# Narrow blocks' hidden layer in two banks, gelu straight out of PSUM; first transfers on two queues; differential keys in quarters

## The chip, the cores and the metric

The kernel runs on the 8 cores of one Trainium2 chip, two cores for each of 4 sequences. The metric is the time of one execution in microseconds, that of the slowest core. The engines are named as in the profile: PE (TensorE), DVE (VectorE), ACT (ScalarE), POOL (GpSimd), SP (SyncE, which issues the transfers).

## What is computed

The input is 4 sequences of 1024 tokens with 128 features, all fp32. Four parts follow each other, each with a residual and a layer norm behind it:

```python
x = L0_attn_x                                            # (4, 1024, 128)
# part 1: four pre-norm layers, 16 heads of 8, causal softmax attention with ALiBi
for i in range(4):
    x1 = x1 + mha(layer_norm(x1), mask, Wi, bi, Wo, bo)
    h = jax.nn.gelu(layer_norm(x1) @ ffn1_w[i].T + ffn1_b[i], approximate=False)   # 512 hidden
    x1 = x1 + (h @ ffn2_w[i].T + ffn2_b[i])
x = _layernorm(x + layer_norm(x1, final_w, final_b))
# part 2: ternary FFN, 128 -> 512 -> 512 -> 512 -> 128
h = silu(tlin(x, w1)) * tlin(x, w2); h = gelu(tlin(h, h1)); h = gelu(tlin(h, h2))
x = _layernorm(x + tlin(h, w3))
# part 3: differential attention, 8 head pairs, no mask, then a projection
x = _layernorm(x + concat([x1 - lv * x2, x2]) @ Wp.T + bp)
# part 4: 8 experts (128 -> 512 -> 128, tanh gelu), each token takes the one with the highest probability
x = _layernorm(x + out * route_prob_max)
```

## The kernel before

Two cores compute parts 1 and 2 of one sequence in full; in parts 3 and 4 each takes its half of the queries. The 1024 tokens are 8 tiles of 128. In part 1 they form three blocks, `BLOCK_TILES`: block 0 is wide (four tiles), blocks 1 and 2 are narrow (two tiles, 256 columns). A *side* is one block's work between two attentions: turning and projecting the attention's output, norm, `hidden` (128 to 512 features, four matmuls), gelu, `ffn2`, norm, and the next layer's q, k and v. There are 3 sides ahead of the first layer (k = 0, 1, 2 for blocks 0, 1, 2) and 12 behind them, 8 of them narrow. Blocks 1 and 2 share their buffers. A *unit* is the attention of four heads over a block: `score` matmuls into a bank, `maxima` on DVE, `found`, then `split` on POOL, `turn_max` on PE, and `max_rows` (a transfer of the maxima into the query buffer); then `turned` scores, `exp` on ACT, and `values` on PE.

q and k are fp32 split into three bf16 parts. `k_out` (ACT) and `q_out` (DVE) take them from PSUM; `part1` and `part2` are ACT copies, `rest` and `part3` subtractions (DVE for k = 0, POOL otherwise). `load(k, part)` on SP then issues 3, 2 and 1 transfers for q and as many for k for part 0, 1, 2. `part1` of block 2 waits until block 1's transfers have landed.

PSUM has 8 banks: one for the values, 7 lent in turn to all other products. The order on each engine comes from a planner (`Plan`, `make_plan`): every task has a cost, a rank (lower goes first), the tasks that it waits for, and for some a time before which it can't start (`at`). The planner plays this through once, writes down each engine's order and each bank's lodger, and the engines then follow these orders strictly, with semaphore waits. So a task that waits holds up all tasks behind it on its engine. Changed costs change only these orders. `("landed", k)` stands in the plan for the arrival of x: 3.7 us for block 0 and 6.8 for blocks 1 and 2. `table=` marks tasks that need ACT's gelu or exp table; Identity runs under either.

In a narrow side before, `hidden` writes each of four products into a bank of its own, ACT copies each to SBUF with the bias (`copy`, L1541), and one `gelu` (L1547) runs in place over the four. In the last part of the ternary FFN, `w3` gives two tiles at a time, and then everything is done per half h (4 tiles): `t_moments`, `t_root` on POOL, `t_norm`, `p_turn`, `t_copy`, `pk`, `pk1`, `pk_rest`, `pk2`, `pk3`, and `keys(h, part)` on SP. Differential units over the first half's keys (`u.first`) can run before the second half's keys are there. The differential scores of all 8 query tiles' later units wait for both.

At the start PE waits for all of POOL's memsets and then runs four matmuls of zeros. SP issues in this order: x of block 0, three weight tensors (`QKV0`), ident, x of blocks 1 and 2, the extra rows of q and k, the constants.

Of the kernel before, what the change touches and what calls it, by code (L numbers as in the profile page):

```python
# [12 lines left out]
P = 128  # L13
# [409 lines left out]
def make_plan(units, sides):  # L423
# [35 lines left out]
    for a in sides:  # L459
        k, c, nt, W = a.index, a.chain, a.nt, a.W  # L460
        behind = [("v", a.prev.index)] if a.prev and a.prev.project is not None else []
        if a.ffn is not None:
# [4 lines left out]
            item(("turn", k), 0.22 * nt, [("normalise", g) for g in sorted({u.stack for u in team})] + behind, ("copy", k, "turn"))  # L467
# [8 lines left out]
            item(("turn_norm", k), 0.22 * nt, norm(k, "first", nt, [("add", k, "proj")]), ("copy", k, "turn_norm"))  # L476
            add("ACT", ("copy", k, "turn_norm"), act_cost(W) + 0.17, [("turn_norm", k)], 0, signals=("emptied",),
                frees=("turn_norm", k))
            for f in range(FT):
                item(("hidden", k, f), f32_cost(W), [("copy", k, "turn_norm")], ("copy", k, f))  # L480
                add("ACT", ("copy", k, f), act_cost(W) + 0.09, [("hidden", k, f)], 0, signals=("emptied",), frees=("hidden", k, f))
            add("ACT", ("gelu", k), act_cost(FT * W), [("copy", k, f) for f in range(FT)], 0, signals=("gelu",), table="gelu")
            for t in range(nt):
                add("PE", ("ffn2", k, t), 1.08, [("gelu", k)] + ([("ffn2", k, t - 1)] if t else []), 0,
                    signals=("full",) if t == nt - 1 else (), takes=t == 0)
# [8 lines left out]
        if a.project is not None:  # L494
# [8 lines left out]
            item(("turn2", k), 0.22 * nt, norm(k, "second", nt, here) + weights + (behind if a.ffn is None else []), ("copy", k, "turn2"))  # L503
# [6 lines left out]
            moved = [("load", a.prev.index, part) for part in range(3)] if behind2 else []  # L510
# [11 lines left out]
            for part in range(3):  # L522
                add("SP", ("load", k, part), 0.55 * (2 * (3 - part) + (part == 0 and l > 0)), [(f"part{part + 1}", k, x) for x in "qk"] + exps, 1, lands=3.0)


    def attend(u):
        n = u.index
        for i, b in enumerate(u.banks):
            masked = bool(u.diagonals("score", i))
            needs = []  # L530
            if u.causal:
                needs = [("load", into[u.layer, blk].index, part) for blk in range(u.blk + 1) for part in range(3)]
# [5 lines left out]
            add("PE", ("score", n, i), 0.012 + cols / 2400 + 0.08 * masked, needs, 9, signals=("ring_full",), takes=True,  # L538
# [16 lines left out]
        for i, b in enumerate(u.st):  # L555
            at = u.st0 + i
            masked = bool(u.diagonals("turned", i))
            tern = [] if u.causal else [("g2", 1, FT - 1)]
            add("PE", ("turned", n, i), 0.012 + u.seen(i) / 2400 + 0.08 * masked, [("max_rows", n)] + tern, 9, signals=("st_full",),
# [21 lines left out]
        add("PE", ("turn_out", g), 0.22 * u.nt, [("evac", g)], 2, signals=("ring_full",), takes=True)  # L581
# [23 lines left out]
    for h in range(2):  # L605
        finals = [a.index for a in sides if a.final and (a.blk == 0) == (h == 0)]
        normed = [("norm", k, "third", t) for k in finals for t in range(sides[k].nt)]
        item(("t_turn", h), 1.25, normed, ("t_copy", h, "in"), 3)
# [20 lines left out]
        add("DVE", ("t_moments", h), 0.85, [("t_stats", h, t) for t in range(HT)], 1, signals=("t_moments",) * HT + ("t_var",))  # L629
        add("POOL", ("t_root", h), 1.0, [("t_moments", h)], 0, signals=("t_rstd",))  # L630
        for t in range(HT):
            add("DVE", ("t_norm", h, t), 0.34, [("t_root", h)], 1, signals=("t_xhat",))
        item(("p_turn", h), 1.25, [("t_norm", h, t) for t in range(HT)], ("t_copy", h, "out"), 1)
        add("ACT", ("t_copy", h, "out"), act_cost(HALF), [("p_turn", h), ("up", h, FT - 1)], 0, signals=("emptied",),
            frees=("p_turn", h))
        was = [("pk3", 0)] if h else []
        moved = [("keys", 0, part) for part in range(3)] if h else []
        item(("pk", h), 0.87, [("t_copy", h, "out")], ("pk_rest", h), 1)
# [1478 lines left out]
```

## Time and profile before

| | |
|---|---|
| median of 3 runs | 818.95 us (818.59 to 819.09) |
| profiled execution | 819.64 us, span of its slowest core 817.8 us |
| spans of the 8 cores | 809.2 to 817.8 us |
| mean granted PE clock | 0.973 to 0.981 |
| busy, core 0 | PE 91%, DVE 74%, ACT 68%, POOL 23% |
| chain that ended last | PE 70%, DVE 9%, issue 8%, ACT 7%, SP's queue 2%, DMA 2% |

The span runs from the first to the last instruction of a core. Busy shares count each engine's instructions; a matmul's end is modelled, so a busy PE isn't PE at its peak. "x4" in a row is a number of instructions merged; an fp32 matmul leaves two records. In brackets stands the idle time ahead of the first one and what ended it.

### The profile page before, as it was taken

The page shows a single profiled execution, that of the slowest core. Times are in us where ns is not written, and L with a number is a line of the kernel's source. Part 1 is how long each engine was busy: PE and PEld are TensorE (multiplying, and loading weights), DVE is VectorE, ACT ScalarE, POOL GpSimd, SP SyncE. Part 2 cuts the span into 40 slices and gives each one's busy share as a digit, 9 for nine tenths or more (in the row PEclk, how much of TensorE's full clock was granted, in tenths as well). Part 3 has the DMA queues.
Part 4 walks back from the last instruction along what each step waited for, and adds up shares of the span by engine and source line. Part 5 has one row for each costly group of instructions (what it writes and reads, how often), then busy time and mean ns, then how long its engine had stood idle before and what let it go on. Part 6 is the DMA issues. An engine that isn't in the chain of part 4 may idle for free.

```text
span 817.8 us, 22431 instructions; the slowest of 8 cores (809.2 to 817.8 us)
## 1 busy us (share of the span) xinstructions
PE 748.0 (91%) x7840; PEld 424.7 (52%) x7840; DVE 602.7 (74%) x1485; ACT 552.6 (68%) x1063; POOL 186.3 (23%) x307
## 2 busy tenths in 40 slices
PE   4599999999989999999899999988999988997996
PEld 2354465565545555545555545543554433344996
DVE  3789879898987999878899888951053688991433
ACT  2247868979785888987877888794333374778552
POOL 1213123224312231513331421230010011410000
PEclk9769999999999999999999999999999998999999
DMA  5454312010100210010210020020013120000000
GB/s 109 123 149 153 96 28 79 3 45 3 45 2 9 79 36 12 14 32 9 79 45 3 6 66 3 9 80 6 1 52 109 53 60 2 2 3 1 1 7 8
DMA packets 38569, 33.19 MB, mean 41 GB/s; under 512 B 6976, under 2 KB 33600, under 8 KB 38208
## 3 DMA queue, kind: packets, MB, share of 16 engines
q1 hardware_dynamic: 38464, 31.76, 14.1%
q8 instruction: 70, 1.15, 0.6%
q14 instruction: 35, 0.29, 0.1%
HBM read 16.23 MB, written 0.26 MB: 20 GB/s over the span
## 4 chain that ended last, share of the span: by engine, by line
PE 70%; DVE 9%; issue 8%; ACT 7%; SPq 2%; DMA 2%; POOL 1%; POOLq 0%; ACTq 0%; DVEq 0%
PE psum L1309 18%; PE psum L1251 11%; PE psum L1264 9%; PE psum L1430 7%; DVE parts L1692 6%; ACT probs L1590 5%; PE psum L1363 4%; PE psum L1371 4%; PE psum L1280 3%; SPq L889 2%; PE psum L1497 2%; PE psum L1393 2%; PE psum L1506 2%; PE psum L1420 2%; PE psum L1334 2%
## 5 line engine op out<-in xcount | busy, mean ns | idle before, releaser
L1692 DVE TENSOR_REDUCE parts<-psum 128x4 f32<-128x512 f32 (+1 forms) x704 | 402.9, 619 | 66.4 <-PE psum L1251 45.7
L1590 ACT ACTIVATE probs<-psum 128x512 f32<-128x512 f32 (+1 forms) x736 | 377.2, 586 | 110.1 <-PE psum L1264 53.8
L1251 PE MATMUL psum<-k_buf,q_buf 64*128 64x512 bf16 (+3 forms) x896 | 196.4, 344 | 14.5 <-issue 3.5
L1309 PE MATMUL psum<-probs,v_aug 128*18 128x256 f32 (+3 forms) x2816 | 192.0, 387 | 12.1 <-ACT probs L1590 11.2
L1264 PE MATMUL psum<-q_buf,k_buf 64*128 64x256 bf16 (+3 forms) x1408 | 190.5, 275 | 4.8 <-DMA q_buf<-maxT 2.4
L1251 PEld LDWEIGHTS psum<-k_buf,q_buf 64*128 64x128 bf16 x896 | 61.8, 95 | 111.6 <-ACT probs L1590 33.5
L1280 PE MATMUL psum<-eye,later 64*128 64x128 bf16 (+1 forms) x1280 | 114.2, 210 | 0.0
L1309 PEld LDWEIGHTS psum<-probs,v_aug 128*18 128x18 f32 x2816 | 65.1, 97 | 77.6 <-ACT probs L1590 26.8
L1264 PEld LDWEIGHTS psum<-q_buf,k_buf 64*128 64x128 bf16 x1408 | 73.7, 95 | 54.3 <-ACT probs L1590 18.6
L1280 PEld LDWEIGHTS psum<-eye,later 64*128 64x128 bf16 x1280 | 85.5, 97 | 20.9 <-issue 2.8
L1100 POOL CAST max_bf<-neg_max 128x8 bf16<-128x8 f32 (+1 forms) x60 | 11.9, 198 | 269.7 <-DVE neg_max L1702 243.9
L1136 POOL TENSOR_TENSOR o_rec<-o_sum,minus_one 128x16 f32<-128x16 f32 (+1 forms) x15 | 53.7, 3582 | 34.7 <-DVE o_sum L1727 34.5
L1686 DVE TENSOR_REDUCE parts<-psum 128x4 f32<-128x512 f32 (+1 forms) x96 | 54.2, 594 | 6.9 <-PE psum L1280 6.5
L1662 ACT ACTIVATE k_buf<-psum,eb 128x256 f32<-128x256 f32 x64 | 26.6, 471 | 23.9 <-PE psum L1497 22.3
L1371 PE MATMUL psum<-f,hid 128*128 128x128 f32 x256 | 38.7, 298 | 2.6 <-ACT hid L1547 1.2
L1363 PE MATMUL psum<-xnT,f 128*128 128x256 f32 (+1 forms) x96 | 37.3, 489 | 0.2 <-ACT xnT L1541 0.2
L1371 PEld LDWEIGHTS psum<-f,hid 128*128 128x128 f32 x256 | 33.4, 203 | 7.7 <-DVE parts L1692 4.0
L1741 DVE TENSOR_TENSOR x<-xb,psum 128x256 f32<-128x256 f32 (+1 forms) x24 | 12.1, 505 | 27.3 <-PE psum L1371 20.4
L1176 POOL TENSOR_TENSOR rstd<-var_eps,neg_half 128x2 f32<-128x2 f32 (+1 forms) x30 | 24.2, 808 | 28.3 <-DVE var_eps L1769 24.7
L1541 ACT ACTIVATE hid<-psum,lcols 128x256 f32<-128x256 f32 (+1 forms) x48 | 25.5, 551 | 6.3 <-PE psum L1363 5.8
L1430 PE MATMUL psum<-k_buf,th 128*128 128x512 f32 x64 | 29.0, 598 | 0.3 <-ACT k_buf L1617 0.3
L1991 DVE TENSOR_TENSOR xhat<-psum,lrows 128x256 f32<-128x256 f32 x16 | 6.8, 425 | 29.3 <-PE psum L1506 24.2
(167 smaller groups left out, 794.5 us busy)
## 6 DMA issues: line engine op xcount, KB each, us to landing
k_buf<-k_part SPq DMA_DIRECT2D x36, 128.0 KB, 2.4
q_buf<-q_part SPq DMA_DIRECT2D x60, 64.0 KB, 2.0
q_buf<-q_part SPq DMA_DIRECT2D x24, 128.0 KB, 2.4
k_buf<-k_part SPq DMA_DIRECT2D x48, 64.0 KB, 2.1
f<-in_layer_f SPq DMA_DIRECT2D x8, 256.0 KB, 3.6
th<-in_tern_h SPq DMA_DIRECT2D x2, 1024.0 KB, 7.7
f<-in_moe_w SPq DMA_DIRECT2D x8, 256.0 KB, 3.4
th<-in_moe_w SPq DMA_DIRECT2D x8, 256.0 KB, 3.1
```

The lines of the kernel that those rows point to most:

```text
L1136: nc.gpsimd.tensor_tensor(o_rec[:, p, 0:nt], sums[:, :, :, HD], minus_one[:, 0:nt, :], ALU.pow).then_inc(A["o_step"], 1)
L1251: mm = nc.tensor.matmul(b[:, col:col + m], queries_of(u)[rows, pair, r * P:(r + 1) * P], k_buf[rows, u.layer % 2, pair, kb * HALF:kb * HAL ...
L1264: mm = nc.tensor.matmul(b[:, col:col + w], k_buf[rows, u.layer % 2, pair, j * P:(j + 1) * P], queries_of(u)[rows, pair, c0:u.W], start=beg ...
L1280: return nc.tensor.matmul(dst, later[rows, turned, part, :], ones, start=False, stop=ends)
L1309: mm = nc.tensor.matmul(bank(PV_BANK)[32 * h:32 * h + SUMS, c0:u.W], v_augs[u.layer % 2][:, j, u.team // 2 * TEAM + h, (HD + 1) * u.part:( ...
L1363: nc.tensor.matmul(dst[:, 0:a.W], f1[:, a.ffn, f * P:(f + 1) * P], turned_of(a), start=True, stop=True)\
L1371: mm = nc.tensor.matmul(dst[:, token_cols(t)], hids[a.chain][:, f, token_cols(t)], f2[:, a.ffn, f, :], start=f == 0, stop=f == FT - 1)
L1430: mm = nc.tensor.matmul(dst, w[:, i, f * P:(f + 1) * P], src(h)[:, i, :], start=i == 0, stop=i == FT - 1)
L1590: nc.scalar.activation(probs[:, at % PROBS, 0:u.seen(i)], b, ACT.Exp).then_inc(A["exp_done"], 1)
L1662: nc.scalar.activation(experts_hidden(b, n)[:, f, :], src, ACT.Gelu_apprx_tanh, bias=eb1[:, n, f:f + 1])\
L1686: taken = nc.vector.tensor_reduce(parts[:, r, h:h + 3:2, c:c + m // P], b[:, 0:2 * m].rearrange("p (h c k) -> p h c k", h=2, k=P), op=ALU. ...
L1692: taken = nc.vector.tensor_reduce(parts[:, r, h, c:c + m // P], b[:, col:col + m].rearrange("p (c k) -> p c k", k=P), op=ALU.max, axis=AX.X)
```

## The change

1. Narrow sides: `hidden2(k, i)` writes two products of 256 columns side by side into one bank, twice; `gelu2(k, f)` takes each product out of PSUM, with the bias, and applies gelu. No Identity copy, no gelu in place. In the plan, the four `gelu2` wait for both `hidden2`. Wide sides stay.
2. Start: `load` is split by q and k, each waiting for its own part. For k = 0, ACT issues the six transfers of k, and only after `part2` of k. The planned landing of x becomes 3.9 us for block 0 and 10.9 for blocks 1 and 2. `part1` of block 2 is planned behind `split` of unit 0.
3. PE begins with 13 matmuls of zeros, after two memsets and not all, and runs 3 more behind the first `turn2`.
4. Part 2 to 3: moments, root, norm, transposes, copy and the whole of the keys' steps are done per two tiles (quarters). `pq_out`, `own` and `pv_out` of the second half are planned behind `pk3`. An exp on an old tensor, `exp_table`, is added behind the last `pk2`.
5. Planner costs: transposes 0.22 per tile becomes 0.03 + 0.11 per tile, a mask 0.08 per bank becomes 0.054 per diagonal, a transfer's issue on the `load` and `keys` tasks 0.55 becomes 0.63 and 0.72, landing 3.0 becomes 2.4.

```diff
-            for f in range(FT):
-                item(("hidden", k, f), f32_cost(W), [("copy", k, "turn_norm")], ("copy", k, f))
...
+            if nt == 4:
...
+            else:
+                for i in range(2):
+                    item(("hidden2", k, i), 2 * f32_cost(W), [("copy", k, "turn_norm")], ("gelu2", k, 2 * i + 1))
+                for f in range(FT):
+                    add("ACT", ("gelu2", k, f), act_cost(W) + 0.1, [("hidden2", k, i) for i in range(2)], 0,
+                        signals=("gelu",), frees=("hidden2", k, f // 2) if f % 2 else None, table="gelu")
...
-                at = (3.7, 6.8, 6.8)[a.blk]
+                at = (3.9, 10.9, 10.9)[a.blk]
...
-            moved = [("load", a.prev.index, part) for part in range(3)] if behind2 else []
+            moved = [("load", a.prev.index, x, part) for x in "qk" for part in range(3)] if behind2 else []
+            if (l, a.blk) == (0, NBLK - 1):
+                moved.append(("split", 0))
...
-                add("SP", ("load", k, part), 0.55 * (2 * (3 - part) + (part == 0 and l > 0)), [(f"part{part + 1}", k, x) for x in "qk"] + exps, 1, lands=3.0)
+                for x in "qk":
+                    add("ACT" if (k, x) == (0, "k") else "SP", ("load", k, x, part), 0.63 * (3 - part + (part == 0 and l > 0 and x == "q")),
+                        [(f"part{part + 1}", k, x)] + exps + ([("part2", k, x)] if (k, x) == (0, "k") else []), 1, lands=2.4)
...
-            add("PE", ("score", n, i), 0.012 + cols / 2400 + 0.08 * masked, needs, 9, signals=("ring_full",), takes=True,
+            add("PE", ("score", n, i), 0.012 + cols / 2400 + 0.054 * marks, needs, 9, signals=("ring_full",), takes=True,
...
+        for i in range(2):
+            mine = range(2 * i, 2 * i + 2)
+            add("DVE", ("t_moments", h, i), 0.4, [("t_stats", h, t) for t in mine], 1, signals=("t_moments",) * 2 + ("t_var",))
+            add("POOL", ("t_root", h, i), 0.7, [("t_moments", h, i)], 0, signals=("t_rstd",))
...
+            item(("pk", h, i), 0.44, [("p_copy", h, i)], ("pk_rest", h, i), 1)
...
-            add("SP", ("keys", h, part), 0.55 * (3 - part), [(after, h)] + end, 1, lands=3.0)
-        add("DVE", ("pq_out", h), 3 * dve_cost(HALF // 2) + 0.15, [("pq", h)], 1, signals=("q_step",) * 3, frees=("pq", h))
+            add("SP", ("keys", h, part), 0.72 * (3 - part), [(after, h, i) for i in range(2)] + end, 1, lands=2.4)
+        add("DVE", ("pq_out", h), 3 * dve_cost(HALF // 2) + 0.15, [("pq", h)] + last_keys, 1, signals=("q_step",) * 3, frees=("pq", h))
...
+                def keep_busy(n):
+
+                    for t in range(n):
+                        nc.tensor.matmul(bank(PV_BANK)[:, token_cols(t)], zeros[:, :], zeros[:, :], start=True, stop=True)
...
+                def hidden2(k, i):
+
+                    a = sides[k]
+                    dst = into_bank(("hidden2", k, i))
+                    pe.wait_ge(C["emptied"], value("emptied", ("copy", k, "turn_norm")))
+                    for j in range(2):
+                        f = 2 * i + j
+                        mm = nc.tensor.matmul(dst[:, j * a.W:(j + 1) * a.W], f1[:, a.ffn, f * P:(f + 1) * P], turned_of(a), start=True, stop=True)
+                    mm.then_inc(C["full"], 1)
...
+                pe.wait_ge(S0["memset"], 2)
+                keep_busy(13)
                 pe.wait_ge(S0["memset"], MEMSETS)
-                for t in range(4):
-                    nc.tensor.matmul(bank(PV_BANK)[:, token_cols(t)], zeros[:, :], zeros[:, :], start=True, stop=True)
...
+                def gelu2(k, f):
+
+                    a = sides[k]
+                    if a.prev.ffn is not None and f == 0:
+                        e.wait_ge(C["full"], value("full", ("ffn2", a.prev.index, a.prev.nt - 1)))
+                    e.wait_ge(C["full"], value("full", ("hidden2", k, f // 2)))
+                    nc.scalar.activation(hids[a.chain][:, f, 0:a.W], bank_of(("hidden2", k, f // 2))[:, f % 2 * a.W:(f % 2 + 1) * a.W], ACT.Gelu,
+                                         bias=lcols[:, a.ffn, B1 + f:B1 + f + 1]).then_inc(C["gelu"], 1)
```

## Rows read from the trace of the kernel before

**Rows 1.** The page: busy time, PE's slices, the experts' gelu.

```profile
PE 748.0 (91%) x7840; PEld 424.7 (52%) x7840; DVE 602.7 (74%) x1485; ACT 552.6 (68%) x1063; POOL 186.3 (23%) x307
...
PE   4599999999989999999899999988999988997996
...
L1662 ACT ACTIVATE k_buf<-psum,eb 128x256 f32<-128x256 f32 x64 | 26.6, 471 | 23.9 <-PE psum L1497 22.3
```

**Rows 2.** Windows, core 0: start:end, length, then busy us by engine.

```profile
14.00:20.00 6.00, 5.48 (x14) 3.35 (x14) 1.84 (x5) 2.67 (x5) 0.00 (x0) 1.00 0.05 12
19.68:27.38 7.70, 2.54 (x15) 1.86 (x14) 5.48 (x15) 4.39 (x9) 3.25 (x5) 0.95 0.62 168
60.00:560.00 500.00, 476.20 (x5928) 266.95 (x5924) 426.11 (x1026) 403.23 (x774) 143.83 (x208) 0.99 0.14 39
648.00:667.00 19.00, 17.22 (x169) 8.47 (x171) 18.43 (x50) 14.76 (x29) 3.58 (x10) 1.00 0.20 59
670.50:735.00 64.50, 58.90 (x566) 23.70 (x568) 61.56 (x127) 42.15 (x86) 14.17 (x30) 0.95 0.02 4
```

**Rows 3.** Timeline, 0 to 31 us: start, length, engine, instruction, [idle before].

```profile
3.00 2.07 PE L1518 MATMUL psum<-zeros 128*128 128x128 f32 x8 [3.00 <-POOL rank L938]
...
5.76 1.01 POOL L1176 TENSOR_TENSOR rstd<-var_eps,neg_half 128x4 f32<-128x4 f32 x1 [2.83 <-DVE var_eps L1769]
...
10.95 0.29 DVE L1760 BATCH_NORM_STATS2 stats<-x 128x6 f32<-128x128 f32 x1 [5.34 <-DMA x<-in_x]
11.16 1.10 DVE L1776 TENSOR_SCALAR xhat<-x,mv,rstd 128x128 f32<-128x128 f32 x4
...
14.52 3.75 PE L1393 MATMUL psum<-xnT,wi 128*128 128x512 f32 x4 [1.02 <-ACT xnT L1541]
...
19.03 0.63 ACT L1572 ACTIVATE k_part<-k 128x512 bf16<-128x512 f32 x1
...
21.36 0.63 ACT L1579 ACTIVATE k_part<-k 128x512 bf16<-128x512 f32 x1 [0.55 <-DVE k L1826]
...
26.77 0.61 SPq L889 DMA_DIRECT2D k_buf<-k_part  x1
...
30.10 0.61 PE L1251 MATMUL psum<-k_buf,q_buf 64*128 64x512 bf16 x2
```

**Rows 4.** Chain that ended last, one piece of the ternary layers.

```profile
583.55 3.43 PE psum L1430 x8
```

**Rows 5.** Timeline, 37 to 45 us, several engines.

```profile
37.69 0.21 DVE L1702 TENSOR_REDUCE neg_max<-parts 128x16 f32<-128x64 f32 x1
...
38.51 0.42 ACT L1572 ACTIVATE q_part<-q 128x256 bf16<-128x256 f32 x1 [8.63 <-DMA k_buf<-k_part]
...
40.24 0.20 POOL L1100 CAST max_bf<-neg_max 128x16 bf16<-128x16 f32 x1
...
43.05 0.64 SPq L1033 DMA_DIRECT2D q_buf<-maxT  x1
...
44.91 0.61 PE L1264 MATMUL psum<-q_buf,k_buf 64*128 64x512 bf16 x2 [1.59 <-DMA q_buf<-maxT]
```

**Rows 6.** ACT's groups by shape, 60 to 560 us.

```profile
L1541 ACT ACTIVATE hid<-psum,lcols 128x256 f32<-128x256 f32 x28 | 12.9, 483 | 3.7 <-PE psum L1363 3.4
...
L1547 ACT ACTIVATE hid<-hid 128x1024 f32<-128x1024 f32 x7 | 7.4, 1057 | 0.1
```

**Rows 7.** Windows: sum over seven narrow blocks' table load, gelu, table load.

```profile
sum 26.30, PE 23.86 PEld 15.18 DVE 23.20 ACT 25.96 POOL 12.27; mean PE 3.41 PEld 2.17 DVE 3.31 ACT 3.71 POOL 1.75
```

**Rows 8.** Timeline, 657 to 671 us, several engines.

```profile
657.09 0.65 PE L1334 MATMUL psum<-ident,x 128*128 128x128 f32 x4
...
665.24 1.84 SPq L889 DMA_DIRECT2D q_buf<-q_part  x3
...
667.17 0.54 SPq L889 DMA_DIRECT2D k_buf<-k_part  x1
...
670.52 5.57 DVE L1692 TENSOR_REDUCE parts<-psum 128x4 f32<-128x512 f32 x9 [3.54 <-PE psum L1251]
```

More of the change, by code:

```diff
@@ L466, in make_plan @@
             x_ready = [("stats", before, "second", t) for t in range(nt)] if l == 0 else [("add", before, "ffn2")]
-            item(("turn", k), 0.22 * nt, [("normalise", g) for g in sorted({u.stack for u in team})] + behind, ("copy", k, "turn"))
+            item(("turn", k), 0.03 + 0.11 * nt, [("normalise", g) for g in sorted({u.stack for u in team})] + behind, ("copy", k, "turn"))
             add("ACT", ("copy", k, "turn"), act_cost(W), [("turn", k)], 0, signals=("emptied",), frees=("turn", k))
@@ L502, in make_plan @@
             weights = late(f"weights{l}") if l else [("landed", 0)]
-            item(("turn2", k), 0.22 * nt, norm(k, "second", nt, here) + weights + (behind if a.ffn is None else []), ("copy", k, "turn2"))
+            item(("turn2", k), 0.03 + 0.11 * nt, norm(k, "second", nt, here) + weights + (behind if a.ffn is None else []), ("copy", k, "turn2"))
             add("ACT", ("copy", k, "turn2"), act_cost(W) + 0.17, [("turn2", k)], 0, signals=("emptied",), frees=("turn2", k))
@@ L528, in attend @@
         for i, b in enumerate(u.banks):
-            masked = bool(u.diagonals("score", i))
+            marks = len(u.diagonals("score", i))
             needs = []
             if u.causal:
-                needs = [("load", into[u.layer, blk].index, part) for blk in range(u.blk + 1) for part in range(3)]
+                needs = [("load", into[u.layer, blk].index, x, part) for blk in range(u.blk + 1) for x in "qk" for part in range(3)]
             else:
@@ L651, in make_plan @@
         add("DVE", ("pq3", h), dve_cost(HALF // 2), [("pq2", h)], 1, signals=("pq3",))
-        add("DVE", ("own", h), 0.75, [("t_norm", h, t) for t in range(HT)], 6, signals=("own_step",) * 2)
-        add("DVE", ("pv_out", h), 2 * dve_cost(HALF // 2), [("pv", h)] + pv, 2, signals=("pv_out",) * 2, frees=("pv", h))
+        add("DVE", ("own", h), 0.75, [("t_norm", h, t) for t in range(HT)] + last_keys, 6, signals=("own_step",) * 2)
+        add("DVE", ("pv_out", h), 2 * dve_cost(HALF // 2), [("pv", h)] + pv + last_keys, 2, signals=("pv_out",) * 2, frees=("pv", h))
+    add("ACT", ("exp_table",), 0.2, [("pk2", 1, i) for i in range(2)], 0, table="exp")
     wide = of_block[CAUSAL, LAYERS - 1, 0][-1]
@@ L1368, in ffn2 @@
                     dst = bank_of(("ffn2", k, 0)) if t else into_bank(("ffn2", k, 0))
-                    pe.wait_ge(C["gelu"], value("gelu", ("gelu", k)))
+                    pe.wait_ge(C["gelu"], value("gelu", ("gelu", k)) if a.nt == 4 else max(value("gelu", ("gelu2", k, f)) for f in range(FT)))
                     for f in range(FT):
```

193 lines of the change are left out of this document (106 added, 87 removed).

## The prediction, written before the changed kernel ran

> **What bounds the kernel now.** I read the page first [rows 1]: PE is busy 91% of the 817.8 us, DVE 74%, ACT 68%. The slices say where PE is not busy: the first two (4 and 5 tenths), then a few at 7 to 8 late. The table of stretches [rows 2] makes three cases of it. From 60 to 560 us (the four causal layers) PE is busy 476.2 of 500 us, DVE 426.1, ACT 403.2: PE sets the pace, but a matmul's modelled end covers short waits, so DVE at 85% and ACT at 81% may be holding it a little. In the first 44.9 us PE has no steady work at all. From 670.5 to 735 (the second half of the differential attention) DVE is busy 61.6 of 64.5: there DVE sets the pace, and just ahead of it DVE stands still for 3.54 us [rows 8].
>
> So I followed the start in order of time [rows 3]. The rstd of block 0 is ready at 6.8 (5.76 + 1.01), yet its norms run at 11.16: DVE takes its tasks in the planned order, and a stats of block 1 stands ahead, which waits for the second x transfer until 10.95. Four matmul records of 512 columns for q and k take 3.75 us, 0.94 each, where eight such records of the ternary layer take 3.43, 0.43 each [rows 4]. Then SP issues block 0's 12 part transfers one after another, from 19.7, when k's first part is done, to 27.4 (26.77 + 0.61), 0.6 us each, and the first score is at 30.10. The next link [rows 5]: unit 0's maxima are found at 37.9 (37.69 + 0.21), but POOL casts them at 40.24. It was held by its subtractions for block 2, which come first in its order and wait for ACT's q part, which waited 8.63 us for the last transfer of block 1 (to 38.51). The maxima's rows are issued at 43.05 and the first turned score comes at 44.91. From there PE is full.
>
> **The change, part by part.**
>
> *First transfers and their order.* (a) The planner's landing time of blocks 1 and 2 goes from 6.8 to 10.9, so block 0's norms come before the stats that wait: 11.16 becomes 6.8, a gain of 4.4. The weights and ident that block 0 needs next are issued ahead of that second x transfer. (b) 13 dummy matmuls instead of 4, from about 1 us on (they no longer wait for every memset) in place of 3.00, and 3 behind the first transposes. The four of before (eight records) took 2.07 us, 0.52 each [rows 3]; 13 at 0.52 end at about 7.9 at the latest, when the norms end too, so they cost nothing; if they raise the clock, they end earlier. What they hide from: PE is otherwise idle. What they buy is the projections at 0.43 instead of 0.94. The q and k matmuls then give 2.0 us, but ACT becomes next: behind q's matmul (0.86) stand DVE's copy (0.7, as its other passes over 512 columns in [rows 8]) and three steps of ACT, q's part, k's copy and k's part, of 0.63 to 0.75 each. With the hops that makes 3.8 us from the first matmul to k's first part, against 5.1 before (14.52 to 19.66): 1.3. The transposes, 0.65 warm [rows 8], give 0.4. Together 1.7, between 0 (the clock doesn't rise, or falls again) and 2.4. (c) k's six transfers are issued by ACT, beside q's six on SP. But the plan lets them start only after k's second part, 2.3 us after the first (19.66 to 21.99), and six at the measured 0.6 take 3.8: 6.1 in place of 7.7, a gain of 1.6. Behind them on ACT wait block 1's and 2's copies and parts (0.42 each and a little more), and POOL and those blocks' loads wait for these; some will stand in front, and I take 0.7 off. 0.9, between -2 and 3.8. The trace has no ACT-issued transfer; SP's 0.6 is the nearest row. In that stretch the DMA engines were 62% busy [rows 2], so they have room for the first half of a doubled rate and not for the whole of it.
> So the first score comes at 30.1 - 4.4 - 1.7 - 0.9 = 23.1. (d) Block 1's 12 transfers follow on SP from about 18, not 27.4, and the new dependence puts block 2's parts behind unit 0's split, so POOL is free when the maxima are found: 2.3 (37.9 to 40.24) goes away. That SP issues the maxima's rows between block 2's transfers (43.05) can stay. Sum 9.3; in the shorter wait DVE does about 0.7 us less of the later units' maxima. Net 8.6, between 4.4 (only a) and 11. Since PE is full from there on, this moves the end by as much.
> The Trainium skill (DMA: Bandwidth & Descriptors, "Issuing engines are not separate DMA queues") says that a second issuing engine saves only the time of issue, usually small. The trace disagrees on the size, since here issue is 7.7 us [rows 3]. By it (c) would give 0 and the time be 0.9 later.
> On (b) the granted clock in the stretch reads 1.00 from 14 to 20 [rows 2] while the records take twice the time; I go by the durations. The Trainium skill (TensorE: Matmul & The Clock Gate, "What's actually happening") says that the idle clock is the low one and activity lifts it. By the column (b) gives 0, by the rule 1.7; the durations side with the rule.
>
> *Narrow blocks' middle layer.* Per narrow block and layer ACT had four Identity copies of 256 columns (0.483 each) and a gelu of 1024 (1.057) [rows 6]: 2.99 us. Now four gelus of 256 out of PSUM with a bias; the nearest row, the experts' gelu of that shape and kind [rows 1], is 0.471: 1.88. 1.1 us less, on seven blocks before 560 (the eighth lies under ternary matmuls): 7.7 us. The two table loads of each stay. ACT isn't the pace: most of this is cover. Against it: the stretch without exponentials gets longer, 3.7 to 4.5 us, and two of seven banks are held through it. In the seven such stretches PE was busy 23.86 of 26.30 us [rows 7], so PE lost little to them. Ends: gain of all 7.7 if ACT held PE throughout; loss of 7 x 0.83 = 5.8 if PE stopped for the added time. I take a quarter of the first, 2.0, since PE idles under 5% but the chain passes through ACT's exponentials. PE's matmuls are the same. The planner's new prices (transposes, masks, issues) reorder everything; the trace can't price that, and I take 0 within 3.
>
> *Quarter steps to the differential keys* [rows 8]. The second half's transposes are at 657.09, then come copy, projection and parts; k's last part goes out at 667.17, behind the second queries' first part (665.24, three issues), and the first maxima of the new keys run at 670.52. In two quarters only the second is on this path. Half widths save 0.55 (norms, of 1.10), 0.3 (root, of 1.01) [rows 3], 0.3 (transposes, of 0.65), 0.4 (projection, of 0.86) and about 0.3 for each of the copy and the four part steps (of 0.63 to 0.75): 3.0. With the queries now planned behind the keys another 1.9 (667.17 - 665.24). So the keys land some 5 us sooner. But DVE had only 3.5 us of idle to give; before that it is busy 18.4 of 19 us [rows 2]. Next late is DVE itself. It gains 3.5, less 0.4 of added small instructions: 3.1, between 0.5 and 4.5. For the first half the same steps lie under the ternary matmuls. The early exponential table lies among exponentials: 0.2 us of ACT at most.
>
> **Sum.** 8.6 + 2.0 + 3.1 = 13.7. The profiled execution took 819.64 (span 817.8 and 1.8 around it): 805.9. The median of the runs is 0.7 below it: 805.2, so 805.
>
> **Rivals.**
> 1. As forecast: 801 to 810, chance 0.53.
> 2. The start gives half: ACT is held by its six issues (blocks 1 and 2 copies late), the clock stays low in the projections, or POOL is late again. For it: three engines' orders must fit together. Against: the 4.4 us is one plain wait. With 4.4 there and 2 of the tail, 0.5 in the middle: 812. Chance 0.20.
> 3. ACT was a hidden bound in the layers: the 7.7 us count in full. For it: exponentials wait for PE and PE's loads for exponentials in turn. Against: ACT is 81% busy. 805 - 5.7, and 1 more from the order: 798. Chance 0.14.
> 4. Slower: the two banks of hidden2, held through a table load and two gelus, stop PE. At 2.2 us for each of eight blocks this is 17.6 and the time 823; from 1.7 us (13.7/8) on it decides. Against: PE had 91% in these stretches with the exponentials stopped as well. A loss by the new order would look the same. Chance 0.09.
> 5. The change doesn't do what it says: the order at the start doesn't change (another wait for the second x), and what is left is lost to the order: 819. Chance 0.04.
>
> A difference under 0.2% (1.6 us) can't be told from none here. Faster: 1, 2, 3, 0.87; same 0.04; slower 0.09. The range 798 to 814 holds cases 1, 2 and most of 3.
>
> **What the changed profile would show.** Block 0's norms at about 7, q and k records near 0.43 each, the first score at 23, the first turned score at 35 to 36. POOL's first cast right behind the first neg_max. No gelu of 1024 columns (8 before), and 32 gelus of 256 columns near 0.47 for as many Identity copies; PE still over 90% busy around them. Tail: k's last part issued ahead of the queries, and no DVE gap of 3.5 us near 655 to 660. Wrong if the first turned score is sooner but the 560 us mark doesn't move with it, if PE idles behind the gelus, or if the first score is later than 26.

## The result and the profile after

The changed kernel takes 830.41 us (median of 4 runs, 827.32 to 831.84) beside 818.95 us for the kernel before on the same chip: a ratio of 1.0136, 95% interval 1.0111 to 1.0161. It is some 11 us slower; the forecast was 805. Executions in which one die's clock was held down are left out of every time and ratio here, which leaves the run with the start alone two of its five.

The page of the changed kernel: busy time, TensorE's slices and its granted clock. It answers to [rows 1].

```profile
span 825.7 us, 22486 instructions; the slowest of 8 cores (816.8 to 825.7 us)
PE 760.3 (92%) x7868; PEld 428.9 (52%) x7868; DVE 599.6 (73%) x1491; ACT 545.2 (66%) x1062; POOL 186.9 (23%) x309
PE   6799999999999999989999989978998998898996
PEclk8689999899999999999999999999999999999999
L1642 ACT ACTIVATE probs<-psum 128x512 f32<-128x512 f32 (+1 forms) x736 | 379.2, 585 | 136.7 <-PE psum L1293 80.7
```

The first two slices of PE are 6 and 7 now, so the start did become denser. Yet PE's busy time is longer, and ACT waits 136.7 us before exponentials. The start in order of time, of the same core, against [rows 3] and [rows 5]; the last column is the idle time before and its releaser.

```profile
start us, us, engine line op out<-in xcount [idle before <-releaser]
1.16 4.97 PE L1246 MATMUL psum<-zeros 128*128 128x128 f32 x26 [1.16 <-POOL minus_one L964]
5.82 1.01 POOL L1200 TENSOR_TENSOR rstd<-var_eps,neg_half 128x4 f32<-128x4 f32 x1 [2.89 <-DVE var_eps L1834]
6.87 1.11 DVE L1841 TENSOR_SCALAR xhat<-x,mv,rstd 128x128 f32<-128x128 f32 x4 [1.20 <-POOL rstd L1200]
8.24 0.97 PE L1363 MATMUL psum<-ident,xhat 128*128 128x128 f32 x4 [2.11 <-DMA ident<-in_ident]
10.29 2.68 PE L1434 MATMUL psum<-xnT,wi 128*128 128x512 f32 x4
15.66 2.12 ACTq L906 DMA_DIRECT2D k_buf<-k_part  x3
18.02 1.20 ACTq L906 DMA_DIRECT2D k_buf<-k_part  x2
21.29 0.54 ACTq L906 DMA_DIRECT2D k_buf<-k_part  x1
24.83 0.39 PE L1280 MATMUL psum<-k_buf,q_buf 64*128 64x512 bf16 x2
32.18 0.20 DVE L1767 TENSOR_REDUCE neg_max<-parts 128x16 f32<-128x64 f32 x1
32.45 0.20 POOL L1124 CAST max_bf<-neg_max 128x16 bf16<-128x16 f32 x1 [8.19 <-DVE neg_max L1767]
33.73 0.65 SPq L1057 DMA_DIRECT2D q_buf<-maxT  x1
```

The norms run at 6.87 (11.16 before), the four records of q and k take 2.68 us (3.75), POOL's cast comes 0.07 us behind the end of the maxima's search (2.3 before), and the first score is at 24.83, 5.3 us sooner. The first turned score is at 37.09, 7.8 us sooner (44.91 before). So the start does what it says. The middle layer too: ACT's groups from 60 to 560 us, against [rows 6].

```profile
line engine op names shapes xcount | busy us, mean ns | idle before us <-releasers
L1598 ACT ACTIVATE hid<-psum,lcols 128x256 f32<-128x256 f32 x28 | 11.0, 474 | 0.1
L1598 ACT ACT_TABLE_LOAD x7 | 9.0, 1283 | 1.5 <-PE psum L1402 1.4
```

28 gelus of 474 ns, and neither copies of 256 columns nor gelus of 1024: ACT does less. Where, then, do 11 us go? The last evacuation of the four layers (o_sb, the 24th of 30) is a mark that all versions have. It comes at 558.63 us before and at 570.48 after, both on core 2:

```profile
558.63 0.38 ACT L1597 ACTIVATE o_sb<-psum 128x256 f32<-128x256 f32 x1 [1.83 <-PE psum L1309]
```

```profile
570.48 0.38 ACT L1649 ACTIVATE o_sb<-psum 128x256 f32<-128x256 f32 x1 [1.83 <-PE psum L1338]
```

As a median over the eight cores the mark is 8.7 us later than before (557.9, 566.7), though the first such evacuation is 5.9 us earlier (61.4, 55.5). Some 15 us are lost inside the four layers, in which nothing was changed but the middle layer, the splitting of the loads by q and k, and the order of tasks. What is left of the tail is 2 us longer (end minus mark, 254.3 before, 256.5 after).

### The profile page after: what moved, and what is told of

It is laid out like the page before. It is cut to its first block, busy times and chain, and to the rows that moved or that the text cites. A ratio compares the mean times of both kernels' runs of the same rounds, so it can differ in the third digit from the quotient of the medians.

```text
span 825.7 us, 22486 instructions; the slowest of 8 cores (816.8 to 825.7 us)
## 1 busy us (share of the span) xinstructions
PE 760.3 (92%) x7868; PEld 428.9 (52%) x7868; DVE 599.6 (73%) x1491; ACT 545.2 (66%) x1062; POOL 186.9 (23%) x309
## 4 chain that ended last, share of the span: by engine, by line
PE 72%; DVE 9%; issue 7%; ACT 6%; DMA 2%; SPq 2%; POOL 0%; POOLq 0%; ACTq 0%; DVEq 0%
PE psum L1338 18%; PE psum L1280 12%; PE psum L1293 10%; PE psum L1471 7%; DVE parts L1757 7%; ACT probs L1642 4%; PE psum L1410 4%; PE psum L1309 4%; PE psum L1402 2%; PE psum L1540 2%; PE psum L1392 2%; PE psum L1363 2%; PE psum L1434 2%; SPq L906 2%; PE psum L1549 2%
## 5 line engine op out<-in xcount | busy, mean ns | idle before, releaser
L1642 ACT ACTIVATE probs<-psum 128x512 f32<-128x512 f32 (+1 forms) x736 | 379.2, 585 | 136.7 <-PE psum L1293 80.7
L1280 PE MATMUL psum<-k_buf,q_buf 64*128 64x512 bf16 (+3 forms) x896 | 193.9, 343 | 18.5 <-DMA k_buf<-k_part 4.0
L1338 PE MATMUL psum<-probs,v_aug 128*18 128x256 f32 (+3 forms) x2816 | 195.3, 392 | 9.3 <-ACT probs L1642 8.3
L1293 PE MATMUL psum<-q_buf,k_buf 64*128 64x256 bf16 (+3 forms) x1408 | 186.0, 278 | 8.7 <-issue 2.0
L1280 PEld LDWEIGHTS psum<-k_buf,q_buf 64*128 64x128 bf16 x896 | 61.4, 95 | 114.3 <-issue 37.0
L1293 PEld LDWEIGHTS psum<-q_buf,k_buf 64*128 64x128 bf16 x1408 | 70.3, 95 | 63.4 <-ACT probs L1642 26.7
L1410 PE MATMUL psum<-f,hid 128*128 128x128 f32 x256 | 36.8, 287 | 0.4 <-DVE parts L1757 0.2
L1410 PEld LDWEIGHTS psum<-f,hid 128*128 128x128 f32 x256 | 31.1, 191 | 6.5 <-issue 3.4
L1163 POOL TENSOR_TENSOR attn<-o_sum,o_rec 128x128 f32<-128x128 f32 (+1 forms) x28 | 13.2, 470 | 62.4 <-DVE o_rec L1798 61.3
L1792 DVE COPY o_sum<-psum 128x144 f32<-128x144 f32 (+1 forms) x28 | 9.6, 342 | 19.7 <-PE psum L1358 19.2
```

Of the source, the lines that this page charges most:

```text
L1280: mm = nc.tensor.matmul(b[:, col:col + m], queries_of(u)[rows, pair, r * P:(r + 1) * P], k_buf[rows, u.layer % 2, pair, kb * HALF:kb * HAL ...
L1293: mm = nc.tensor.matmul(b[:, col:col + w], k_buf[rows, u.layer % 2, pair, j * P:(j + 1) * P], queries_of(u)[rows, pair, c0:u.W], start=beg ...
L1338: mm = nc.tensor.matmul(bank(PV_BANK)[32 * h:32 * h + SUMS, c0:u.W], v_augs[u.layer % 2][:, j, u.team // 2 * TEAM + h, (HD + 1) * u.part:( ...
L1410: mm = nc.tensor.matmul(dst[:, token_cols(t)], hids[a.chain][:, f, token_cols(t)], f2[:, a.ffn, f, :], start=f == 0, stop=f == FT - 1)
L1642: nc.scalar.activation(probs[:, at % PROBS, 0:u.seen(i)], b, ACT.Exp).then_inc(A["exp_done"], 1)
```

## The experiments

Four parts can be undone apart: the start (landing times, first transfers, dummy matmuls, loads by ACT), the quarter steps, the middle layer, and the planner's prices for transposes and masks. The planner makes every engine's order from prices, so each part also changes the order of everything. All runs are timed beside the kernel before on their chip.

**One part at a time on the kernel before.** The prices alone (no instruction differs), the middle layer alone, the start alone, the quarter steps alone:

```
-  item(("turn", k), 0.22 * nt, ...
+  item(("turn", k), 0.03 + 0.11 * nt, ...
...
-  add("PE", ("score", n, i), 0.012 + cols / 2400 + 0.08 * masked, ...
+  add("PE", ("score", n, i), 0.012 + cols / 2400 + 0.054 * marks, ...
...
-  item(("t_turn", h), 1.25, ...
+  item(("t_turn", h), 0.47, ...
```

> The kernel before with nothing but the planner's new prices for transposes and masks (same instructions, other orders). If the loss of the changed kernel lies in the new orders that these prices give, this run is slower than before by much of 16 to 20 us, near 835. If it lies in the hidden layer's banks, it stays within 3 us of before, 816 to 822.

> The kernel before with nothing but the narrow blocks' hidden layer changed (two banks of two products, four gelus out of PSUM). If the two banks held through the table load stop PE, this is slower, 830 or more, with ACT waiting longer for turned scores. If my working of it holds, it gives 2 us back: 817.

> The kernel before with nothing but the start changed (planned landings, loads split by q and k with the new price, k's first transfers issued by ACT, 13 + 3 dummy matmuls). If the 9 us by which the first turned score comes earlier reach the end, 810. If the orders that follow from it in the four layers lose them again, 819 or more, with the 9 us gone by the second layer.

> The kernel before with nothing but the quarter steps to the differential keys and what is planned behind them. The four layers keep their order, so only the tail can move: 816 by my working (3.1 us less); 819 if DVE's gap there was not worth anything, 821 or more if the added small instructions cost.

| run | median us | before | ratio [95%] |
|---|---|---|---|
| prices alone | 824.14 | 818.25 | 1.0074 [1.0046, 1.0103] |
| middle layer alone | 827.86 | 818.25 | 1.0128 [1.0094, 1.0163] |
| start alone | 805.53, 806.16 | 818.25 | 0.985 (two times, no interval) |
| quarter steps alone | 817.47 | 818.25 | 0.9999 [0.9978, 1.0020] |

The start gives 12.4 us, more than the 8.6 forecast, and the quarter steps nothing. Both others cost: 6 us with no instruction changed, and 10 us for an edit that takes work from ACT.

**Order and edit crossed.** To part the middle layer's edit from its order, a list of each engine's tasks is taken from one plan and followed by the other form:

```
+  first = make_plan(units, sides, not PAIRED)   # the other form's own order
+  first.run()
   plan = make_plan(units, sides)
+  plan.forced = other_form(first.order, sides)  # hidden 1, 3 -> pair 0, 1; gelu -> its four parts; copies go
   plan.run()
```

> The kernel before with the narrow blocks' middle layer in two banks and the gelu out of PSUM, and nothing else, but every engine keeps the order that it had before: the planner first plans the kernel before, and each engine then has to take its tasks in that order (the second and fourth middle product become the two pairs, the gelu becomes its four parts, the four copies go). The same edit with an order of the planner's own was 1.3% slower (about 10 us). Theory A, the order: what was lost is the new order, the edit itself costs nothing, so this is 814 to 820 us beside 818.5 (forecast of the middle term: 2 us gained). Theory B, the edit: two banks that wait full for four gelus and a table load stop PE, whatever the order, so this is 824 to 829 us.

> The other half of the cross: the instructions of the kernel before (four products into four banks, four copies, one gelu per narrow block), in the order that the planner gave to the two-bank form. The copies run as soon as their product is there. Theory A, the order: the loss comes along with the order, 825 to 830 us though no part of the edit is in it. Theory B, the edit: 816 to 821 us.

The edit in the old order: 819.73 us, 1.0032 [1.0011, 1.0053]. The old instructions in the new order: 825.23, 1.0102 [1.0072, 1.0131]. So the order carries 8.3 of the 10 us, and the edit itself 2.6, a loss and no gain. With one order, two traces can be laid side by side. PE's idle time ahead of the score matmuls and of the second product, 60 to 560 us, core 2, first before, then with the edit:

```profile
L1251 PE MATMUL psum<-k_buf,q_buf 64*128 64x512 bf16 (+3 forms) x703 | 148.9, 330 | 12.6 <-issue 4.3 <-ACT probs L1590 2.9 <-DVE parts L1692 2.2
L1371 PE MATMUL psum<-f,hid 128*128 128x128 f32 x240 | 35.1, 291 | 2.6 <-ACT hid L1547 1.2 <-DVE parts L1692 1.0
```

```profile
L1325 PE MATMUL psum<-k_buf,q_buf 64*128 64x512 bf16 (+3 forms) x703 | 148.5, 330 | 15.1 <-ACT probs L1683 4.7 <-issue 4.1 <-DVE parts L1785 3.4
L1455 PE MATMUL psum<-f,hid 128*128 128x128 f32 x240 | 35.8, 294 | 1.1 <-DVE parts L1785 0.4 <-ACT hid L1631 0.3 <-ACT hid L1639 0.2
```

The wait for the gelu is 1.5 us shorter, but the wait for a free bank (released by ACT's exponentials or DVE's maxima) 3.0 us longer, 5.1 to 8.1. A last run of this kind keeps the two pairs, but empties both banks with four copies and leaves the old gelu.

> The kernel before in its own order; the narrow middle layers' four products go in two pairs into two banks, as in the change, but are emptied by four copies as before, at the places of the second and fourth copy, and the gelu stays as it was. So the two banks come free before the gelu and ScalarE's work is that of before. The full edit in this order was 0.32% slower (2.6 us), with more waits for banks ahead of the scores (15.1 us for 12.6 on one core). Theory, banks held through the table load and the gelus cost these 2.6 us: 816 to 819 us. Rival, pairing the products costs them: 820 to 821 us.

820.04 us, 1.0015 [1.0002, 1.0028]: 1.2 us slower, between the kernel before and the full edit, whose interval overlaps. Held banks may be half of the edit's price; the run doesn't settle it.

**Is any new order as bad?** Two shams move one price by 0.01 us and change no instruction:

```
-  SWITCH = 0.12            (first)       -  HOP = 0.06            (second)
+  SWITCH = 0.13                          +  HOP = 0.05
```

> The kernel before with one price of the planner moved by 0.01 us (the charge for a change of kind of work on PE, 0.12 to 0.13); no instruction differs, only their order. Theory A, the order: an order that was made with another price that no one can call better or worse lands elsewhere by several us, 812 to 830; the one move alone changes the time by over 3 us in one of this and its twin at least. Theory B: 817 to 820 us, since no work was changed.

> The twin: the kernel before with the planner's charge for a signal between engines moved from 0.06 to 0.05 us; no instruction differs. Theory A, the order: 812 to 830 us, and this and its twin differ by over 3 us or both stand over 3 us off 818.5. Theory B: 817 to 820 us.

818.97 (1.0019 [1.0005, 1.0033]) and 816.92 (0.9992 [0.9974, 1.0010]). They reshuffle the layers (single marks move by up to 10 us and come back), and the end moves by 1.6 us at most. With the first sham the layers' last mark is 4.1 us later (median of the cores) and the end 0.5. So my expectation, that every order lands several us elsewhere, fell.

**Do bad orders lose by score banks that go alone?** In the bad orders more score banks are issued without a partner on the other half of the array's rows (in the changed kernel 370, in the kernel before 298, counted in the orders). So some pairs were issued one after the other:

```
+  pairs = [it[1:] for it in plan.order["PE"] if it[0] == "fill" and len(it) == 3 and units[it[1][1]].causal]
+  apart = pairs[::12]
   shift = [0, ...]
+  if len(items) == 2 and items in apart:
+      shift = [0, len(steps[0])]
```

> The kernel before in its own order, with one thing changed on PE: in every twelfth of the pairs of score banks of the four layers (43 of 514) the second bank's products are issued after the first one's and not turn about with them, so that only one half of the array's rows has work at a time. By the planner's prices the shorter partners of these 43 add up to 10.6 us. Theory, lost pairing: PE time lost by banks that go alone reaches the end nearly in full, so this is 826 to 830 us. In the orders run so far, 36 and 32 more banks go alone than before (5.5 and 5.0 us by the same prices) and they were 6 and 8 us slower. Rival: PE has slack there and what counts is when other engines' work becomes ready: 818 to 821 us.

818.65 us, 1.0009 [0.9993, 1.0026]: no change. But the run doesn't decide between the two, since the pairs weren't parted. In 17 of the 43 one bank has a single product, and the order of issue is the same either way; the other 26 add up to 6.6 us by the prices. And in the trace even those run together. This is the first of the 43 on core 2. All three products of its first bank (one score, two of the mask) were issued ahead of the second bank's three:

```profile
28.08 0.62 PE L1251 MATMUL psum<-k_buf,q_buf 64*128 64x512 bf16 x2
28.48 0.32 PE L1280 MATMUL psum<-eye,later 64*128 64x64 bf16 x4
```

The two scores start at 28.08 and 28.09, ahead of any mask. PE's busy time from 60 to 560 us didn't grow either (median of the cores 474.5 before, 473.7 here). The Trainium skill (TensorE: Matmul & The Clock Gate, "Why this matters for your kernels") says that products on distinct row groups run at once. The traces agree, with paired records starting within 0.01 us of each other (203.41 and 203.42 in the trace of before), and here also where they were issued apart.

So lost pairing stays open. For it: with the old start, orders with 288, 290, 298, 330 and 340 banks alone took 818.97, 816.92, 818.25, 825.23 and 824.14 us, and with the new start those with 302, 310, 324 and 370 took 804.33, 805.67, 810.39 and 830.41 (the last and the first with the new middle layer). Against it: of the 3584 records of scores and masks as many start within 0.03 us of the one ahead in the changed kernel (1490) as in the same instructions with the old prices (1490).

**Does a late transfer reach the end?** In the kernels run so far one time went along with the end better than all others: the last transfer of keys in the layers. So 12 tiny transfers were put ahead of it on SP, and in a second run ahead of an earlier block's keys (those of layer 2, first block, with the layers counted from 0; the expectation below calls it layer 1 of four):

```
+  if (k, part) == (11, 2):      # (6, 2) in the second run
+      for i in range(12):
+          sp.dma_start(spare[:, i, :], x_in[0:1, 0, 0:16]).then_inc(S0["spare"], 16)
```

> The kernel before in its own order; only ahead of the last part of the last queries and keys of the four layers (layer 3, third block) SP issues 12 tiny transfers into a spare tile, so that these keys are issued some 6 us later (12 by 0.5 us) and no other transfer of a layer is. In the 14 kernels seen so far this is the transfer whose time goes along with the end: issued at 473.8 us before, 6.0 later in the changed kernel (end 10.9 later), 9.7 and 10.8 later in the two runs with the middle layer's order (8.2 and 8.4), 10.9 earlier with the new start (9.6 earlier). Theory, the last keys gate the end of the layers: 4 to 6 us slower, 822 to 824. Rival, they only go along with it because attention as a whole is late: 0 to 1 us, 818 to 819.

> The same 12 tiny transfers, ahead of the last part of an earlier block's keys (layer 1 of four, first block), at 267 us by the planner, whose first scores follow as closely as the last ones' do. Theory, only the last keys count, since behind earlier ones the planner's order has other blocks' work: 0 to 2 us slower, 818 to 820. If every such delay is passed on, as after the last keys, 822 to 824.

822.76 us, 1.0052 [1.0034, 1.0071], and 823.24 us, 1.0060 [1.0036, 1.0084]. Both are passed on, so it isn't the last keys alone. The rows tell why. SP's transfers and the first score with the new keys in the first of the two runs, core 4:

```profile
474.90 3.57 SPq L1026 DMA_DIRECT2D spare<-in_x  x12
479.11 0.60 SPq L890 DMA_DIRECT2D k_buf<-k_part  x1
481.66 0.61 PE L1256 MATMUL psum<-k_buf,q_buf 64*128 64x512 bf16 x2 [4.05 <-DMA k_buf<-k_part]
```

and the same score before, on the same core:

```profile
477.70 0.39 PE L1251 MATMUL psum<-k_buf,q_buf 64*128 64x512 bf16 x2 [0.64 <-DMA k_buf<-k_part]
```

The transfers held SP for 3.57 us, and PE stood 4.05 us at that score where it had stood 0.64. PE takes its tasks in order, so the turned scores and the output projection that stand behind the score in its order wait with it. The very next mark is 5.0 us later (median of the cores, 483.7 to 488.8), and every mark up to the end stays 5.0 to 6.5 later. In the second run the marks are 3.7 to 3.9 us later in the first blocks behind the delay and 5.1 to 5.8 from there to the end. In these two runs a late transfer stops the tasks behind it, and nothing later makes it good. That isn't so of every lateness: the first sham made up most of its 4.1 us behind the layers.

**Can the order be mended by hand?** The middle layer alone again, with every task of the last side chain ahead of the planner's others:

```
+  if len(task) > 1 and task[1] in (11,) and task[0] in URGENT:
+      rank -= 10
```

> The middle layer's edit alone, in an order of the planner's own as in the run that was 1.3% slower, but every task of the side chain that ends in the last keys (layer 2's feed-forward and layer 3's projections of the third block) goes ahead of the planner's other tasks. The planner then issues the last keys 11 us earlier than in that order. Theory, the last keys: most of the order's 8 us come back, 818 to 821 us. Rival, the loss is spread over the layers or lies in other tasks: 825 to 829 us.

823.66 us, 1.0060 [1.0040, 1.0081]: half of the 10 us is back by the times of the runs, not most. In the profiled executions the last keys left 7 us sooner than in that order (476.4, 483.5), but the mark at the end of the layers hardly moved (564.0, 564.5). The theory of the last keys as the one cause fell here too.

**The parts together.** All but the middle layer; the changed kernel's instructions in that run's order; start and quarter steps alone; the changed kernel with the old prices; and the same instructions in the order of the run with start and quarter steps:

> The changed kernel with the narrow blocks' middle layer as before (four banks, four copies, one gelu): the new start, the new prices, the quarter steps. Sum of the parts run alone: start 12.5 us gained, prices 6 lost, quarters 0: 812 us. By lost pairing: 36 more banks go alone in this order than before (298 to 324 over the whole kernel, 3.3 us by the prices), so 818 less 12.5 plus about 3 is 807 to 811 us. If the loss of the changed kernel lies in the start or the prices meeting each other, over 820 us.

> Every instruction of the changed kernel, but each engine's order is the one that the planner makes for it with the middle layer as before. Theory, the order: the edit costs about 2.5 us in a given order (as it did in the order of the kernel before), so this is 2 to 4 us above the run that leaves the middle layer alone and well under the changed kernel: 808 to 816 us. Rival, the edit itself costs more beside the new start: 824 to 830 us, as the changed kernel.

> The new start and the quarter steps, with the planner's old prices and the old middle layer. Both parts alone: 12.5 us gained and nothing, so 804 to 807 us; in the changed kernel the quarter steps were forecast to give 3.1 us, which with the new start would make 802 to 803.

> The changed kernel with the planner's old prices for transposes and masks: new start, new middle layer and quarter steps, in the planner's own order. By the parts run alone: start and quarters 805.7, the middle layer's edit 2.6 more, and what its own order costs, 8.3 in the kernel before: 816 to 817 us. If that order is as bad as the one of the changed kernel (15.5 us over the same instructions in another order), 822 to 826 us. If an order made with the old prices happens to serve the new start, 808 to 811 us. The planner of this kernel puts the last keys 4 us later than in the run with start and quarters alone.

> The same instructions as the run beside it (changed kernel, old prices), but every engine keeps the order that the planner makes with the middle layer as before, that of the run that took 805.7 us. The edit's own price in a third order: it was 2.6 us in the order of the kernel before and 4.5 in the one with all but the middle layer, so 808 to 811 us. Were the edit worth what was forecast in an order that suits the new start, 803 to 805 us.

| start and quarters, and | order made with | median us | ratio [95%] |
|---|---|---|---|
| nothing more | itself | 805.67 | 0.9846 [0.9819, 0.9873] |
| prices | itself | 810.39 | 0.9910 [0.9878, 0.9941] |
| prices, middle layer | middle layer as before | 814.88 | 0.9969 [0.9951, 0.9987] |
| prices, middle layer | itself (the changed kernel) | 830.41 | 1.0136 [1.0111, 1.0161] |
| middle layer | middle layer as before | 806.93 | 0.9863 [0.9845, 0.9880] |
| middle layer | itself | 804.33 | 0.9832 [0.9815, 0.9849] |

The last line is the finding. It is the changed kernel, instruction for instruction, with the planner's old prices for transposes and masks, and it takes 804.33 us: 26 us less than the changed kernel. It is the lowest time of all, though its interval overlaps that of start and quarters alone. The two middle-layer orders also cross over: on the kernel before the planner's own order cost 8 us, here it gains 2.6 (806.93 to 804.33), and with the new prices it costs 15.5 (814.88 to 830.41). The edit in a given order costs 2.6, 4.5 and 1.3 us in three orders (the last within the intervals), and gains in none.

Both traces of equal instructions, by stretch: start:end, length, busy us of PE, PEld, DVE, ACT, POOL, granted clock. First the changed kernel, then the one with the old prices, core 2 of each:

```profile
60.00:170.00 110.00, 103.86 (x1259) 56.02 (x1256) 95.55 (x229) 81.20 (x158) 30.58 (x44) 0.97 0.26 73
300.00:436.00 136.00, 128.65 (x1557) 71.44 (x1560) 111.63 (x269) 102.96 (x202) 38.84 (x57) 0.97 0.11 30
```

```profile
60.00:170.00 110.00, 105.41 (x1366) 58.77 (x1367) 101.05 (x245) 87.05 (x171) 30.93 (x47) 1.00 0.24 69
300.00:436.00 136.00, 132.19 (x1649) 75.06 (x1642) 120.86 (x293) 108.41 (x212) 40.53 (x61) 1.00 0.11 28
546.63 0.38 ACT L1649 ACTIVATE o_sb<-psum 128x256 f32<-128x256 f32 x1 [1.83 <-PE psum L1338]
```

In the same time the good order gets through more: 1366 matmuls for 1259, DVE 101.05 us for 95.55, ACT 87.05 for 81.20. All three get less done in the bad one. PE isn't much idler there (6.14 us for 4.59 in the first stretch); its fewer records are longer. The granted clock is part of it: 0.97 for 1.00 in both stretches, so PE spent part of them at the lower of its levels, 1.2 GHz, where the good order stayed at 2.4. Over the whole span the median core was granted 0.970 for 0.979. At that mark the bad order is 20.6 us behind (medians, 566.7 and 546.1): 8.6 at the end of the first layer, 13.0 after the second, 17.3 after the third. It is spread, with no single place. Of the 22.1 us between the median spans (823.2, 801.1) PE idles for 7 (64.2, 57.1), and the other 15 lie in its busy time (759.1, 743.8), for the same 7868 records. One minus the clock, times the span, is 8 us more (24.7, 16.9), which is an estimate of how much of the 15 the clock can explain at most. What makes the rest, and which moved tasks cause it all, was not tried and stays open.

## Why the prediction was wrong

**The step that failed** is the one sentence at the end of the middle layer: "The planner's new prices (transposes, masks, issues) reorder everything; the trace can't price that, and I take 0 within 3." The runs price the transposes and masks at 26.1 us in the changed kernel (830.41 against 804.33), 4.7 without the middle layer and 6 on the kernel before. The new price of an issue was never put back by itself. The bound of 3 had no row behind it, and it should have been the widest term of the sum. The fourth rival had a time of 823 and "a loss by the new order would look the same", with 0.09 for both; the order needed a case of its own. That 804.33, the time without the new prices, meets the forecast is in part luck: its terms were off in both directions.

**Start, 8.6.** Right in kind and in place, too small in size: 12.4 us. (a) The norms at 6.87, forecast 6.8. (b) The projections' records are 0.67 us each, not 0.43; the granted clock over them is 0.72, so part of them ran at the lower level, 1.2 GHz. Behind them the first score is at 24.83, forecast 23.1, and the first turned score at 37.09, forecast 35 to 36. That it came sooner and the mark near 560 us did not is the sign that the prediction itself gave for being wrong. The 2.11 us wait for ident ahead of the transposes was not in the working. (c) ACT's issues do come in three stretches between its other tasks, at 0.71 us each for the first three. By the Trainium skill (DMA: Bandwidth & Descriptors, "Issuing engines are not separate DMA queues") a second issuer saves only issue time. The rows fit: it saves SP six issues of 0.6 us, and no run took it out alone. (d) POOL's 2.3 us went, as forecast. As a median over the cores 6.9 us of it stand at the first mark (61.4 to 54.5) and 10.0 at the end of the layers, which are in another order; the rest is that the slowest core, by which the time goes, lies nearer to the others (span 817.8 beside a median of 812.2 before, 804.5 beside 802.8 here).

**Middle layer, 2.0 gained.** Wrong in sign: a loss of 1.3 to 4.5 us in a given order. ACT's relief is real, some 8 us (402.57 busy of 500 before, 394.49 with the edit in the same order, core 2 of both), but it was all cover. I counted the quarter because "the chain passes through ACT's exponentials"; the rows show PE waiting more for banks instead. That fits rival 4's mechanism, at 0.3 us for each of eight blocks and not the 2.2 that it was given; the run with the pairs copied leaves open whether held banks are all of it.

**Quarter steps, 3.1.** Nothing. The step that failed is "Next late is DVE itself. It gains 3.5". The gap did close, but it moved. DVE in the 30 us and the 18 us behind the 60th us after the layers' last mark, before and with the quarter steps alone, core 2:

```profile
618.63:648.63 30.00, 28.64 (x131) 13.08 (x130) 16.69 (x39) 9.64 (x15) 1.43 (x7) 1.00 0.22 71
648.63:666.63 18.00, 15.85 (x156) 6.84 (x157) 14.08 (x34) 12.63 (x26) 2.94 (x8) 1.00 0.25 67
```

```profile
617.46:647.46 30.00, 29.34 (x95) 12.19 (x93) 12.18 (x23) 4.81 (x7) 1.21 (x6) 1.00 0.19 54
647.46:665.46 18.00, 16.36 (x165) 8.74 (x165) 17.29 (x50) 14.63 (x31) 3.39 (x9) 1.00 0.26 73
```

DVE's idle time in the second stretch goes from 3.92 to 0.71 us, and in the first from 13.31 to 17.82. The sum is 17.2 before and 18.5 after, which fits maxima that were done ahead of the gap and now fill it. An engine that is full behind a gap gains by closing it only if work is brought forward, and none was. The keys too left no sooner. On core 2 their last transfer was issued 103.2 us after the mark before (558.6 to 661.9) and 105.6 with quarters (557.5 to 663.1). The second quarter was turned and copied by 656.9, but its projection ran at 658.50, behind scores that waited for exponentials.

## What to carry to other kernels

Where an order written ahead of time comes out of prices, every price is an edit of the whole kernel: time a change once with the old order kept and once with its own, and treat the order's share as an unknown as wide as the largest term. A price that looks like a correction need not make a better order: on core 2 of the kernel before the records of four transposes span 0.66 us (median) and of two 0.44, the new prices are 0.47 and 0.25 and the old ones 0.88 and 0.44, and the order with the old ones was 26 us better. In engines that take tasks in order, a task placed right where its transfer lands has little slack: in both runs that tried it, 12 small transfers ahead of one block's keys came back as 4 to 5 us at the end.

## What the hardware showed that was not expected

- Score banks on the two halves of the array's rows ran together even where one bank's products were all issued first (the records start at 28.08 and 28.09), and PE's busy time in the layers didn't grow (474.5 us before, 473.7 with the 43 pairs issued apart).
- Twelve transfers of 64 bytes held SP's queue for 3.57 us on core 4, 0.30 each, where transfers of 64 KB took 0.6 each. They were forecast at 0.5.
- Four gelus of 256 columns out of PSUM with a bias take 474 ns each, as an Identity copy of that shape does (483 [rows 6]). The bias and the source cost nothing that shows.
